# Node update of a message-passing layer: Mish's square and the first layer norm on ScalarE in place of VectorE

**Trace summary.** The page is one execution under the profiler, slowest core; times in us unless marked ns, Lnnn a source line. Parts: engine busy times, 40 slices in busy tenths (PEclk is TensorE's granted clock), DMA queues, the critical chain, the costliest instruction groups (busy, mean ns, idle before and its releaser), DMA issues. The chain is left out here.

```text
span 4161.0 us, 64472 instructions
## 1 busy us (share of the span) xinstructions
PE 3346.6 (80%) x15056; PEld 2436.2 (59%) x15056; DVE 2761.1 (66%) x6042; ACT 1222.0 (29%) x2877; POOL 2198.0 (53%) x2770
## 2 busy tenths in 40 slices
PE   6999999679997988888564899699600659976798
PEld 4888888545554777776321787588500127742676
DVE  5333333279996899999333899788413658843698
ACT  0111111058886555555110111122100112211222
POOL 1111111376663788887344576566584657755332
PEclk9999999889998999999677999799755879988899
DMA  3333333444443444443267576688400879978798
GB/s 113 118 115 118 116 117 115 153 122 141 140 141 117 126 131 131 131 131 109 78 209 230 162 217 199 188 256 258 125 6 4 247 234 307 306 242 262 248 296 264
DMA packets 380028, 699.30 MB, mean 168 GB/s; under 512 B 88890, under 2 KB 91497, under 8 KB 379818
## 3 DMA queue, kind: packets, MB, share of 16 engines
q1 hardware_dynamic: 313658, 506.57, 37.4%
q0 software_dynamic: 66288, 191.78, 16.4%
HBM read 403.31 MB, written 294.76 MB: 168 GB/s over the span
## 5 line engine op out<-in xcount | busy, mean ns | idle before, releaser
L933 PE MATMUL sums_p_sum<-sums_msg,sums_same 128*128 128x512 f32 x474 | 314.5, 778 | 173.1 <-DMA sums_msg<-x,sums_idx 75.6
L236 PE MATMUL sort_p_out<-sort_w_lo,sort_xT_hi 128*128 128x512 f32 x948 | 371.4, 392 | 0.0
L236 PE MATMUL sort_p_out<-sort_w_hi,sort_xT_hi 128*128 128x512 f32 x948 | 371.2, 392 | 0.0
L430 DVE TENSOR_TENSOR sort_res<-sort_p_out,sort_bias 128x512 f32<-128x512 f32 x158 | 109.3, 692 | 391.3 <-PE sort_p_out L236 391.3
L933 PEld LDWEIGHTS sums_p_sum<-sums_msg,sums_same 128*128 128x128 f32 x474 | 91.4, 228 | 394.9 <-issue 227.4
L533 POOL CAST sort_pos_i<-sort_rank 125x1 int32 (+1 forms) x80 | 17.0, 212 | 571.6 <-DVE sort_rank L419 514.8
L908 DVE COPY sums_res<-sums_p_sum 128x512 f32<-128x512 f32 x237 | 163.3, 689 | 227.0 <-PE sums_p_sum L933 226.3
L236 PE MATMUL sort_p_out<-sort_w_hi,sort_xT_lo 128*128 128x512 f32 x948 | 271.7, 408 | 0.0
L236 PEld LDWEIGHTS sort_p_out<-sort_w_lo,sort_xT_hi 128*128 128x128 f32 x948 | 178.6, 188 | 40.6
L236 PEld LDWEIGHTS sort_p_out<-sort_w_hi,sort_xT_hi 128*128 128x128 f32 x948 | 178.3, 188 | 39.9
L898 ACT CAST sums_same<-all_same 128x128 f32 (+1 forms) x237 | 69.7, 297 | 427.7 <-PE sums_p_sum L933 388.7
(11 more groups left out here) (440 smaller groups left out, 10524.6 us busy)
## 6 DMA issues: line engine op xcount, KB each, us to landing
sums<-sums_res SPq DMA_DIRECT2D x237, 256.0 KB, 4.1
from_src<-sort_res SPq DMA_DIRECT2D x79, 256.0 KB, 2.0
from_dst<-sort_res SPq DMA_DIRECT2D x79, 256.0 KB, 2.6
from_x<-sort_res SPq DMA_DIRECT2D x79, 256.0 KB, 2.0
sums<-messages_res SPq DMA_DIRECT2D x79, 256.0 KB, 2.0
update_fx<-from_x SPq DMA_DIRECT2D x79, 256.0 KB, 2.6
x<-update_res SPq DMA_DIRECT2D x79, 256.0 KB, 3.9
conv_xt<-x SPq DMA_DIRECT2D x79, 256.0 KB, 3.0
```

The lines of the kernel that those rows point to most:

```text
L236: ins = nc.tensor.matmul(out, x_half[:, i, :], w_half[:, j, :], start=n == 0, stop=n == len(products) - 1)
L430: nc.vector.tensor_tensor(res[n][s % 2][:, :], p_out[n][:, :], bias[n][:, :], ALU.add)\
L933: nc.tensor.matmul(p_sum[s][:, :], same[s][:, :], msg[s][:, :], start=True, stop=True)\
```

**Starting point.**

| of the kernel before | |
|---|---|
| median of 3 runs | 4157.68 us |
| profiled execution, its own time | 4162.7 us |
| its span in the profile | 4161.0 us |
| first Mish step to last scaling in the node update | 1358.7 to 2004.1 us |
| busy from 1700 to 1800 us: VectorE | 98.56 us |
| TensorE matmul | 86.78 us |
| GpSimd | 82.17 us |
| ScalarE | 52.77 us |
| granted TensorE clock there | 1.00 |

**Task.**

```python
def mish(x):
    return x * jnp.tanh(jax.nn.softplus(x))
u = mish(jnp.concatenate([x, agg], axis=-1) @ W3 + b3)
out = u @ W4 + b4
y = x + out
mu = jnp.mean(y, axis=-1, keepdims=True)
var = jnp.mean(jnp.square(y - mu), axis=-1, keepdims=True)
layer = (y - mu) * jax.lax.rsqrt(var + LN_EPS) * gamma + beta
x1 = _layernorm(x + layer)       # a second layer norm
```

**Change tried.** ScalarE makes (e + 1) squared with `Square` and then the logarithm of it plus 1, which is the same number as d + 2; VectorE's product for d goes. For the first layer norm VectorE makes only a 128x1 shift, and ScalarE applies scale and shift, at lag 10 between Mish's logarithm and its inverse. `make_y` gets a wait for the norm of two tiles earlier, as `y` has two buffers.

```diff
--- before.py
+++ after.py
@@ -652,6 +652,16 @@
         self.nc.scalar.activation(self.w[s][:, :], self.w[s][:, :], ACT.Ln, bias=self.two[:, 0:1])\
             .then_inc(self.log_made, 1)
 
+    def square(self, act, t, s):
+        wait(act, self.exp_made, t + 1)
+        self.nc.scalar.activation(self.w[s][:, :], self.w[s][:, :], ACT.Square, bias=self.one[:, 0:1])\
+            .then_inc(self.d_made, 1)
+
+    def log_of_square(self, act, t, s):
+        wait(act, self.d_made, t + 1)
+        self.nc.scalar.activation(self.w[s][:, :], self.w[s][:, :], ACT.Ln, bias=self.one[:, 0:1])\
+            .then_inc(self.log_made, 1)
+
     def inverse(self, act, t, s):
         wait(act, self.log_made, t + 1)
         self.nc.scalar.activation(self.w[s][:, :], self.w[s][:, :], ACT.Exp, scale=-1.0).then_inc(self.inv_made, 1)
@@ -1084,7 +1094,7 @@
         xb = st.slots(st.sb, "xb", 4, [P, D])
         aT = Halves(st, "aT", [P, KC, P])
         mish = Mish(nc, st, "mish", 4)
-        mish.two = c["two"]
+        mish.one = c["ones"]
         u, uT = st.slots(st.sb, "u", 2, [P, D]), Halves(st, "uT", [P, KC, P])
         y, y_norm = st.slots(st.sb, "y", 2, [P, D]), st.slots(st.sb, "y_norm", 4, [P, D])
         res = st.slots(st.sb, "res", 2, [P, D])
@@ -1175,16 +1185,12 @@
                 def make_y(t, s):
                     wait(dve, out_product, t + 1)
                     wait(dve, biased, t + 1)
+                    wait(dve, norm_y.made, t - 1)
                     nc.vector.scalar_tensor_tensor(y[s % 2][:, :], p_out[s % 2][:, :], -2.0, xb[s][:, :],
                                                    ALU.mult, ALU.add).then_inc(y_step, 1)
                     wait(dve, y_step, t + 1)
                     norm_y.sums(dve, y[s % 2][:, :], t, s % 2)
 
-                def scale_y(t, s):
-                    wait(dve, summed, t - 3)
-                    wait(dve, norm_x.made, t - 3)
-                    norm_y.scale(dve, y_norm[s][:, :], y[s % 2][:, :], t, s % 2)
-
                 def norm_sums(t, s):
                     wait(dve, summed, t + 1)
                     norm_x.sums(dve, y_norm[s][:, :], t, s)
@@ -1197,7 +1203,7 @@
                     wait(dve, u_turned, t - 1)
                     mish.finish(dve, u[s % 2][:, :], t, s)
 
-                over_tiles(dve, NT, 4, (6, lambda t, s: mish.product(dve, t, s)), (10, scale_y), (13, count),
+                over_tiles(dve, NT, 4, (10, lambda t, s: norm_y.scale_on_act(dve, t, s % 2)), (13, count),
                            (7, finish), (3, rest_of_agg),
                            (12, lambda t, s: norm_x.scale_on_act(dve, t, s)), (5, make_z), (9, make_y), (11, norm_sums),
                            (7, rest_of_u))
@@ -1214,12 +1220,18 @@
                     wait(act, out_product, t - 1)
                     copy_blocks(nc, uT.hi[s % 2][:, :, :], p_uT).then_inc(uT.hi_made, 1)
 
+                def scale_y(t, s):
+                    wait(act, summed, t - 3)
+                    wait(act, norm_x.made, t - 3)
+                    norm_y.finish_on_act(act, y_norm[s][:, :], y[s % 2][:, :], t, s % 2)
+
                 def scale_x(t, s):
                     wait(act, res_turned, t - 1)
                     wait(act, stored[s % 2], landed(t, s % 2, 2) - 16)
                     norm_x.finish_on_act(act, res[s % 2][:, :], y_norm[s][:, :], t, s)
 
-                over_tiles(act, NT, 4, (3, copy_turned), (12, scale_x), (6, lambda t, s: mish.log(act, t, s)),
+                over_tiles(act, NT, 4, (3, copy_turned), (6, lambda t, s: mish.square(act, t, s)), (12, scale_x),
+                           (6, lambda t, s: mish.log_of_square(act, t, s)), (10, scale_y),
                            (6, lambda t, s: mish.inverse(act, t, s)), (7, copy_u),
                            (5, lambda t, s: mish.exp(act, t, s)), (9, lambda t, s: norm_y.root(act, t, s % 2)),
                            (11, lambda t, s: norm_x.root(act, t, s)))
```

**After the run.** Run time went up by 1.4%.

The kernel after took 4222.49 us in the median (4207.51 to 4228.83, 4 runs), the one before 4158.66 us in the runs beside it. The ratio is 1.0145, with a 95% interval from 1.0116 to 1.0174: slower by about 60 us by the ratio, 64 us by the medians, where a gain of 50 us was forecast.

What follows compares the result with a forecast made beforehand. VectorE was taken to bound the node update, with a VectorE-ScalarE loop keeping it above its floors. A tile of 7.4 us, 0.65 us less on some 75 tiles, gave 49 us and so 4108 us, range 4082 to 4142.

Steps and rivals of the forecast that it cites:

- VectorE bounds the stage: Node update: VectorE has no idle time before its large operations and takes 8.06 us a tile.
- 1.60 us a tile comes off it: Node update, VectorE: the product (1.06 us) and the scaling (0.54 us) leave; a 128x1 shift of 0.1 to 0.64 comes.
- a loop through two in-order engines: Node update: ScalarE's and VectorE's lists wait on each other, 7.5 to 8.1 us a tile if GpSimd waits stay.
- floors: Node update, not expected to be reached: VectorE alone 6.6 to 7.1 us a tile, TensorE about 7.0.
- ScalarE's leg: Node update, second norm's shift to first norm's inverse root: 3.6 us, plus about 0.7 net for the first norm's scaling.
- the waits for GpSimd stay as they are or shrink: Node update, VectorE: waits for GpSimd unchanged in the loop, with u's partly going as GpSimd's work starts later.
- VectorE's leg: Node update, first norm's inverse root to the next second-norm shift: 3.6 us, losing 0.54 and gaining 0.1 to 0.64.
- the wait of u: Node update, VectorE: u carries about 0.5 us of wait for GpSimd (1.18 us, 0.67 at its shortest), which partly goes.
- The rival: Node update: both shifts and u each meet a whole GpSimd operation; loop 8.4 us, kernel near 4184; slower had chance 0.07.
- the 7.4 forecast: Node update: a tile takes 7.4 us, 0.65 us less, on some 75 tiles, 49 us in all.

**Why the prediction was wrong.**

The main cause: in most tiles the 128x1 shift of the second layer norm, which VectorE makes, waited 2 us for GpSimd, and this wait lies on a loop through VectorE and ScalarE that sets the pace: ScalarE's list runs from that shift to the inverse root of the first norm, and VectorE's from there to the next such shift. A tile grew from 8.06 us to about 9.4 in most tiles and 9.15 in the mean. With that one shift reading its mean from PSUM, so that it has only one input in SBUF, it took 0.14 us and the kernel 4119.7 us in place of 4222.5.

**That VectorE bounds the stage, and that 1.60 us a tile comes off it.** Right for the bound and for the two operations taken away, the product (1.06 us) and the first norm's scaling (0.54). But VectorE's busy time rose, from 7.9 us a tile (98.6% of 8.06) to 8.4 (92.3% of 9.15), as its waits for GpSimd stand inside its records. With the square alone on ScalarE, which takes off only the product, the kernel took 4105.7 us, a tile 7.36 us.

**That a loop through two in-order engines would keep the stage from its floors.** Right. The floors were 6.6 to 7.1 us a tile. From the second shift's end to the first norm's inverse root ScalarE's leg was forecast to grow from 3.6 us by 0.7; it went from 1701.52 to 1705.68 us, 4.16 us, so it grew by 0.56.

**That the waits for GpSimd stay as they are or shrink, because GpSimd's work starts later.** This step failed. VectorE's leg, from the inverse root to the second norm's shift, was forecast at 3.6 us less the scaling's 0.54 and plus 0.1 to 0.64 for the first norm's new shift, so 3.2 to 3.7, and less if the wait of u fell. It took from 1705.68 to 1710.93, 5.25 us. Of the 1.55 us or more beyond that, the second shift gives 2.03 - 0.64 = 1.39 us; u did not get faster (1.15 against 1.18 us), and the first shift took 0.78 us, more than the 0.64 allowed for it. GpSimd's work did start later, as ScalarE now releases it behind two other operations (GpSimd stands 2.05 us a tile before gamma, where it stood 1.15). But that is no gain: it moved GpSimd's list under VectorE's. The gather's issue had begun 2.29 us after the second shift, and now begins 0.32 us ahead of it. The shift had met the last 0.6 us of the addition of beta; now it meets the gather's issue and the whole addition of b4 behind it. When only the addition of b4 was put ahead of the gather in GpSimd's list, so that the shift meets the end of that addition, the shift took 0.64 us, a tile 8.05 us and the kernel 4157.6 us.

**The range and the rival.** The loop had been put at 7.5 to 8.1 us a tile if the waits stayed, but the forecast of 4108 us took 7.4, and the range ended at 4142 us, about 7.85 us a tile. So even the loop's own upper end, 8.1 us a tile or some 4161 us, lay outside it. The rival was that both shifts and u each run into a whole GpSimd operation, with 8.4 us a tile and 4184 us; slower had a chance of 0.07. It had the right mechanism and too low a price. Only the second shift met a whole operation, and it waited through two GpSimd instructions in a row; the first shift and u met about half of one. In 9 of 59 tiles the second shift did not wait, and such a tile took 1511.46 - 1503.91 = 7.55 us, near the 7.4 forecast.

**The two halves.** The forecast took them for one. The square alone gave 49 us of gain, as VectorE still released GpSimd and the phases stayed: the gather's issue began 2.28 us after the second norm's shift, as before (2.29). The norm alone cost 165 us (4319.7 against 4155.1 us): it is the half that moves GpSimd, and u, the product and the first shift then took 5.3 us a tile. The whole change, with both, cost 64 us, which is not the sum of the halves. Even with both shifts short (4121.0 us) it is behind the square alone.

The Trainium skill, SBUF — State Buffer, section "Who interferes with whom", says that a VectorE instruction with two SBUF inputs contends with a GpSimd instruction that reads SBUF, and that one with at most one SBUF input outside the two-port modes does not. The runs agree: 2.03 us in most tiles with two SBUF inputs, 0.14 us with one of them in PSUM, 0.20 us with a per-partition scalar in its place.

**What to carry to other kernels.**

Where VectorE and GpSimd both work from SBUF, a VectorE instruction with two SBUF inputs is to be priced by what GpSimd runs at that moment, not by its size: the same 128x1 shift took 0.14, 0.64 and 2.03 us here. A tiny one that another engine waits for should have one SBUF input. Before work is moved to an engine that releases GpSimd, draw the new turn as a closed loop, and price each such instruction with the longest run of GpSimd instructions that it may meet. Move one half at a time: here the square alone took 49 us off and the norm alone added 165.

**What the runs showed of the hardware.**

The wait of the second shift has two values under what looks like the same phase. In the kernel after, timeline:

```profile
1501.53 1.00 POOL L1062 DMA_INDIRECT update_agg<-sums,update_agg_idx  x1 [0.16 <-issue]
...
1501.85 2.02 DVE L1037 SCALAR_TENSOR_TENSOR update_norm_x_shift<-update_norm_x_moments,update_norm_x_inv 128x1 f32<-128x1 f32 x1
...
1502.55 1.30 POOL L1148 TENSOR_TENSOR update_xb<-update_xt,update_b 128x512 f32<-128x512 f32 x1
...
1503.91 0.81 ACT L1042 ACTIVATE update_res<-update_y_norm,update_norm_x_shift,update_norm_x_inv 128x512 f32<-128x512 f32 x1 [3.44 <-DVE update_norm_x_shift L1037]
...
1510.88 1.01 POOL L1062 DMA_INDIRECT update_agg<-sums,update_agg_idx  x1 [0.16 <-issue]
...
1511.20 0.14 DVE L1037 SCALAR_TENSOR_TENSOR update_norm_x_shift<-update_norm_x_moments,update_norm_x_inv 128x1 f32<-128x1 f32 x1
...
1511.46 0.81 ACT L1042 ACTIVATE update_res<-update_y_norm,update_norm_x_shift,update_norm_x_inv 128x512 f32<-128x512 f32 x1 [1.90 <-DVE update_norm_x_shift L1037]
```

Both start 0.32 us after the gather's issue; one takes 2.02 us, the other 0.14. By the mean of 1.737 us, about (2.03 - 1.737) / (2.03 - 0.14) of the 59 tiles, so 9, are short; a count of the timeline from 1420 to 1960 us gives 9 too. The short one shows that the gather's issue by itself need not hold the shift up. Where the shift is held up, it gets no turn between the gather's issue and the addition of b4, whose record starts as the gather's ends. Between GpSimd's additions of beta and x, 0.08 us apart, the first shift does get in (its record ends at 1706.50, the addition of x starts at 1706.57), and u does behind the addition of x. What decides between the two values was not tried and stays open.

GpSimd waits as well. Its 128x1 copy of the gather's indices, which now starts while u runs, takes 0.64 us and ends with u (1708.42 and 1708.38). In the kernel before, where u had ended by then, the same copy took 0.18 us:

```profile
1704.96 0.18 POOL L1061 COPY update_agg_idx<-all_sum_row_i 128x1 int32 x1
```

TensorE's granted clock was 1.00 from 1400 to 1900 us in the kernel before, and 0.95 to 0.97 in the kernel after, where it waited 1.5 us a tile for u. The norm alone had 0.86 to 0.91 with a wait of 2.5 us. It is not what cost the time: the loop that set the pace of the kernel after has no TensorE work in it.
